# One VectorE instruction for every second unit's scores, and one block for front end and attention

## The chip, the cores and the metric

The kernel runs on one core of a Trainium2 chip. The metric is the device time of one execution in microseconds. Matmuls run on TensorE (PE in the profile, PEld its weight loads), copies and elementwise work on VectorE (DVE), ScalarE (ACT) and GpSimd (POOL), and SyncE (SP) issues nearly all DMAs.

## The reference, cut to what matters

Two layers of cross attention and feed-forward run over `x` (32 x 64 rows of 256) with a context of the same size. The part that matters here is the second layer's attention: all 2048 rows attend to all 2048 context rows, 16 heads of 16, with integers in place of queries, keys, values and probabilities.

```python
q = _fq_sym(q, axis=-1); k = _fq_sym(k, axis=-1); v = _fq_sym(v, axis=2)
attn = jnp.einsum('bhqd,bhkd->bhqk', q, k)
attn = jax.nn.softmax(attn.astype(jnp.float32), axis=-1)
attn = _fq_unsigned(attn, axis=-1)          # round(attn / max * 255)
out = jnp.einsum('bhqk,bhkd->bhqd', attn, v)
```

Ahead of it stand a linear attention and a feed-forward layer whose activations are rounded to 8-bit integers row by row, behind it a layer of four experts.

## The kernel before, in words

Three stages follow one another, each a block of instruction streams, one stream per engine; at the end of a block all engines meet in a barrier. `weights` loads and turns weights. `front` goes through the rows in 8 groups of two tiles (a tile is 128 rows) and makes, for the second attention, the keys `kT`, the queries `qT` with their scales `sq`, and the integer values `v_int`. What is left of the last two groups is done in the third stage, by functions called `rest(k)`, one on each engine, between the units of the first block. At the end of `front` SP waits for a memset (L1193) of the slots that hold query tiles and then issues six DMAs (`load_queries`, L278 and L280) for the first two tiles.

`attention_and_experts` does 16 tiles x 16 heads = 256 units. A block (`BODY`) is 32 units, two tiles; the first block is written out, since `rest` is threaded through it, the others are one loop. A unit has 128 queries and 2048 keys:

- TensorE makes the scores as two halves of 1024 keys, each two matmuls of 512 columns into two of the 8 PSUM banks (`scores`, L1657);
- VectorE copies each half to SBUF and takes its maximum in the same instruction (first half L1913, second half L1923, which goes on from the first's maximum); `max_a` counts first halves, `max_b` second halves. The second half of unit u - 1 stands behind the first half of unit u;
- GpSimd makes from the maximum the bias of the exponential (L2031), ScalarE the exponential as bytes with its sum (L1985), SP turns it by a DMA (`turn`, L1611), GpSimd widens the bytes to bf16 five units later (L2040), and TensorE multiplies with the values eight units later (L1751);
- once per tile VectorE divides the output (L1930, L1933).

There are four score buffers (`NS`), so a first half waits for the exponential four units before it (`exp_made`). First halves alternate between banks 0, 1 and banks 4, 5 (only 0, 1 in the first block), second halves are always in banks 2, 3, outputs in 6 and 7. SP's queue is written out unit by unit; `rest(u)` of SP stands ahead of `turn` of unit u, and holds among others the turns of the integers of `rest`: of `zq` (L1618), `hq` (L1623) and `qn` (L1629).

The integers of `rest` on VectorE: at unit 10 `zf` is scaled and rounded (L1863, twice) and brought to bf16 (L1866); at units 18 and 19 the hidden layer's `hq` (L1891), whose scaling ScalarE has done at units 14 and 15 (L1972). The hidden product (L1686) waits for the turn of `zq`, ScalarE's Gelu (L1967) for that product, and unit 10's exponential stands behind the Gelu on ScalarE.

In `front`, for the last group, VectorE rounds the values in two instructions (L957), TensorE turns them, VectorE and ScalarE copy them; VectorE also makes the last `hq` (L940), which SP turns (L454).

## Time and profile before

| | |
|---|---|
| median of 3 runs | 1021.68 us (1019.55 to 1022.50) |
| profiled execution | 1015.24 us, of which 1013.5 us are the span |
| busy over the span | PE 721.3 us, DVE 881.6, ACT 720.4, POOL 649.7 |
| mean granted TensorE clock | 0.876 of full speed |

The span is the time from the first to the last instruction of the profiled execution. Busy time says how long an engine worked, not what it waited for; the rows further down say that. The granted clock is 1.0 at 2.4 GHz and 0.5 at 1.2 GHz.

### The profile page before, as it was taken

How to read it: one execution, taken by the hardware profiler on the slowest of the kernel's cores; microseconds unless marked ns; L12 is line 12 of the kernel's file. 1: busy time of each engine (PE TensorE's matmuls, PEld its weight loads, DVE VectorE, ACT ScalarE, POOL GpSimd, SP SyncE). 2: the span in 40 equal slices, each digit the busy share in tenths (PEclk: the TensorE clock that was granted, in tenths of full speed). 3: DMA queues.
4: the chain of work that ended last, by engine and by line, in shares of the span. 5: the costliest groups of instructions: out<-in, count | busy, mean ns of one | idle time of the engine just before them, and what ended most of it. 6: DMA issues, size and time to landing. Idle time of an engine off the chain costs nothing.

```text
span 1013.5 us, 22141 instructions
## 1 busy us (share of the span) xinstructions
PE 721.3 (71%) x7484; PEld 448.2 (44%) x7573; DVE 881.6 (87%) x1638; ACT 720.4 (71%) x778; POOL 649.7 (64%) x637
## 2 busy tenths in 40 slices
PE   5888889897565666666666666666666666756897
PEld 4677677775322332233233333333323333324797
DVE  2768888889698999899999999999999999996433
ACT  3475555554567767889899899899899889996220
POOL 3323223333145678889889889889889889889100
PEclk9999999998676779688988889888898798799799
DMA  7312343442335649786566566566566565557301
GB/s 265 58 32 50 72 88 83 88 68 40 61 63 84 120 95 200 149 122 121 108 116 123 107 121 120 108 116 123 104 124 117 111 121 113 112 112 132 46 41 42
DMA packets 358536, 103.38 MB, mean 102 GB/s; under 512 B 345670, under 2 KB 356188, under 8 KB 358492
## 3 DMA queue, kind: packets, MB, share of 16 engines
q1 hardware_dynamic: 358288, 102.81, 51.4%
q8 instruction: 23, 0.38, 0.2%
q14 instruction: 21, 0.17, 0.1%
q10 hardware_dynamic: 204, 0.02, 0.0%
HBM read 13.39 MB, written 3.15 MB: 16 GB/s over the span
## 4 chain that ended last, share of the span: by engine, by line
DVE 31%; issue 28%; PE 7%; DMA 3%; POOL 2%; DVEq 1%; ACT 1%; SPq 1%; POOLq 0%; ACTq 0%
DVE s_score L1913 17%; DVE s_score L1923 11%; DMA v1T<-s_prob 3%; PE ps L1332 2%; POOL s_pT L2040 2%; PE ps L1657 1%; PE ps L1291 1%; PE ps L1342 1%; PE ps L1751 1%; ACT s_prob L1985 1%; PE ps L1316 1%; DVE qT L1418 0%; DVE qT L1432 0%; DVEq L1911 0%; SPq L1611 0%
## 5 line engine op out<-in xcount | busy, mean ns | idle before, releaser
L1985 ACT ACTIVATE s_prob<-s_score,s_bias,sq_tile 128x2048 uint8<-128x2048 f32 x256 | 535.9, 2093 | 86.7 <-POOL s_bias L2031 76.0
L1657 PE MATMUL ps<-kT,v1T 128*128 128x512 bf16 x942 | 345.7, 447 | 227.5 <-DVE s_score L1923 199.3
L2040 POOL TENSOR_SCALAR s_pT<-v1T 128x2048 bf16<-128x2048 uint8 x256 | 486.0, 1899 | 24.7 <-DMA v1T<-s_prob 4.4
L1923 DVE TENSOR_SCALAR_CACHE_REDUCE s_score<-ps,s_smax 128x1024 f32<-128x1024 f32 x256 | 327.5, 1279 | 1.4 <-PE ps L1657 1.4
L1913 DVE TENSOR_SCALAR_CACHE_REDUCE s_score<-ps 128x1024 f32<-128x1024 f32 x256 | 312.2, 1220 | 14.3 <-PE ps L1657 7.3
L1657 PEld LDWEIGHTS ps<-kT,v1T 128*128 128x128 bf16 x1024 | 62.6, 99 | 369.0 <-DVE s_score L1923 348.5
L1751 PEld LDWEIGHTS ps<-x_all,s_pT 128*128 128x128 bf16 x4096 | 148.7, 100 | 91.2 <-issue 39.3
L1751 PE MATMUL ps<-x_all,s_pT 128*128 128x16 bf16 x4096 | 145.9, 172 | 6.7 <-POOL s_pT L2040 6.7
L2031 POOL TENSOR_SCALAR s_bias<-s_smax,sq_tile 128x1 f32<-128x1 f32 x256 | 67.7, 265 | 81.8 <-DVE s_score L1923 33.2
L1169 POOL TENSOR_SCALAR f_k<-f_k 128x512 bf16<-128x512 f32 x8 | 4.9, 618 | 75.9 <-DVE f_k L1046 75.9
L1985 ACT ACTIVATION_READ_ACCUMULATOR s_prob<-s_score,s_bias,sq_tile 128x1 f32 x256 | 47.8, 187 | 0.0
L513 PE MATMUL ps<-f_ctxT,early 128*128 128x256 f32 x128 | 32.3, 399 | 2.4 <-ACT f_ctxT L749 2.4
L1418 DVE TENSOR_TENSOR qT<-ps,qT 128x1024 f32<-128x1024 f32 (+1 forms) x4 | 4.9, 1225 | 32.8 <-PE ps L1291 25.1
L1472 POOL TENSOR_SCALAR s_veps<-s_mv 128x4 f32<-128x4 f32 x4 | 0.9, 230 | 50.0 <-DVE s_mv L1426 48.2
L1332 PE MATMUL ps<-qT,late 128*128 128x128 f32 x256 | 31.9, 287 | 0.8 <-ACT qT L1390 0.8
L1332 PEld LDWEIGHTS ps<-qT,late 128*128 128x128 f32 x256 | 31.8, 204 | 1.4 <-issue 1.1
L586 PEld LDWEIGHTS ps<-f_v,f_kp 128*128 128x128 f32 x256 | 30.8, 197 | 1.3 <-issue 0.3
L586 PE MATMUL ps<-f_v,f_kp 128*128 128x68 f32 x256 | 30.3, 278 | 0.0
L556 PE MATMUL ps<-early,f_ctxT 128*128 128x256 f32 x128 | 29.6, 384 | 0.0
L513 PEld LDWEIGHTS ps<-f_ctxT,early 128*128 128x128 f32 x128 | 24.8, 199 | 6.8 <-ACT f_ctxT L749 2.9
L1138 POOL TENSOR_SCALAR f_var_a<-f_mv 128x2 f32<-128x2 f32 x8 | 1.8, 224 | 39.3 <-DVE f_mv L869 39.3
L556 PEld LDWEIGHTS ps<-early,f_ctxT 128*128 128x128 f32 x128 | 23.7, 190 | 3.2
(204 smaller groups left out, 924.3 us busy)
## 6 DMA issues: line engine op xcount, KB each, us to landing
v1T<-qT SPq DMA_DIRECT2D x32, 128.0 KB, 2.8
v1T<-s_prob SPq DMA_TRANSPOSE x256, 3.1
ctx<-in_ctx SPq DMA_DIRECT2D x8, 256.0 KB, 3.2
qT<-in_L_ffn_w SPq DMA_DIRECT2D x2, 1024.0 KB, 6.8
late<-in_L_ffn_gate_up_proj SPq DMA_DIRECT2D x4, 512.0 KB, 5.9
out<-qT SPq DMA_DIRECT2D x4, 512.0 KB, 2.7
x_all<-in_x SPq DMA_DIRECT2D x1, 1792.0 KB, 12.3
x_kept<-x_all SPq DMA_DIRECT2D x4, 256.0 KB, 2.5
```

Source lines behind the costliest of these rows:

```text
L513: last = pe.matmul(dst[:, oc * GR:oc * GR + GR], w[:, c, oc * P:oc * P + P], src[:, c, :], start=(c == 0), stop=(c == KC - 1))
L556: last = pe.matmul(bank(VK[i])[:, n * D:n * D + D], ctxT[:, c, i * P:i * P + P], w[:, c, :], start=(c == 0), stop=(c == KC - 1))
L586: last = pe.matmul(bank((PAIR0, PAIR1)[i] + j // 4)[:, n * (j % 4):n * (j % 4) + n], kp[:, i, j * P:j * P + P], v2[:, i, j].rearrange("p b ...
L1291: last = pe.matmul(self.both(self.OUT)[:, D * i:D * i + D], self.oT[:, c, :].rearrange("p (r e) -> p e r", e=E)[:, i, :], self.keep["wp"][ ...
L1332: last = pe.matmul(self.both((self.GATE, self.UP)[part])[:, cols], self.keep["gu"][:, c, e, n:n + P], self.yT[:, c, e * P:e * P + P], star ...
L1657: last = pe.matmul(bank((home(at), SB)[half] + n), q_tile[:, at.slot(), at.head() // 2, at.head() % 2, :], keep["kT"][:, at.head() // 2, c ...
L1751: last = pe.matmul(bank(O_BANK + v.slot())[:, cols], pT[:, v.k % NV, n, :], keep["v_int"][:, n, cols], start=(n == 0), stop=(n == KB - 1))
L1913: dve.tensor_scalar(score[:, n, 0:HALF], both(home(at)), 1.0, None, ALU.mult, ALU.max, accum_out=smax[:, n, 0:1]).then_inc(max_a, 1)
L1923: dve.tensor_scalar(score[:, n, HALF:ROWS], both(SB), 1.0, smax[:, n, 0:1], ALU.mult, ALU.max, accum_out=smax[:, n, 1:2]).then_inc(max_b, 1)
L1985: act.activation(prob[:, at.k % NP, :], score[:, n, :], ACT.Exp, bias=bias[:, n:n + 1], scale=sq_tile[:, at.slot(), 0, at.head():at.head() ...
L2031: pool.tensor_scalar(bias[:, at.k % NS:at.k % NS + 1], smax[:, at.k % NS, 1:2], sq_tile[:, at.slot(), 1, at.head():at.head() + 1], LN_UNSI ...
L2040: pool.tensor_scalar(pT[:, v.k % NV, :, :].rearrange("p (w j) q -> p w j q", j=2), words[:, v.k % NW, :].bitcast(U8).rearrange("p (w q j) ...
```

## The change

From unit 32 on an even unit's scores are put into four neighbouring banks and copied by one VectorE instruction of 2048 columns (`all_scores`); odd units keep two halves. The banks of odd units alternate, and TensorE fills two banks of the wide instruction as soon as the wide instruction before it is done, the other two when the first half before it is done (`whole_order`). VectorE's order from unit 32 on is: second half of k - 1, all of k, first half of k + 1. In the first block the halves stay in banks 0, 1 and 4, 5, and `rest` uses banks 2, 3 and 7.

The barrier between `front` and the attention goes: both are one block, and each engine waits instead for counters of the front end's last work (`front_over`). SP issues the loads of the first two query tiles inside `front`, ahead of the last group's turns of `hq`; the memset of their slots waits for the first of the two value roundings (`KC + 3`) instead of both and more.

The integers of `rest` (`zf`, `zq`, `hq`) move from VectorE to ScalarE, to units 8, 14 and 15 of its stream; SP's turn of `zq` moves from ahead of unit 8's probabilities to ahead of unit 10's, that of the first `qn` from 12 to 13.

```diff
@@ build
-        front(nc, whole, tensors, ...)
+        block = whole.enter_context(nc.Block(no_gpsimd_drain=True))
+        front(nc, block, whole, tensors, ...)
@@ front
-        block = stack.enter_context(nc.Block())
+        NB = 4
+        keep["front_over"] = [(v_turned, KB // NB), (v_evac, KC + 2), (v_step, 2 * KC + 4),
+                              (made, MADE + PADDED + 1)] + [(t, 16 * G) for t in k3_turned]
@@ front, SP
+                if l + 1 == G:
+                    sp.wait_ge(made, MADE + PADDED + 1)
+                    for i in range(TPG):
+                        sp.wait_ge(q_turned[i], 16)
+                    sp.wait_ge(q_step, 4)
+                    for t in range(2):
+                        load_queries(sp, keep, qT, t, t)
                 if 0 <= a < G:
                     for i in range(TPG):
                         sp.wait_ge(hq_made, TPG * a + i + 1)
...
-            sp.wait_ge(made, MADE + PADDED + 1)
...
-            sp.wait_ge(q_step, 4)
-            for t in range(2):
-                load_queries(sp, keep, qT, t, t)
@@ front, GpSimd
-                    pool.wait_ge(v_step, 2 * KC + 2)
+                    pool.wait_ge(v_step, KC + 3)
                     pool.memset(v1T[:, 0, :], 0.0).then_inc(made, 1)
@@ attention_and_experts
-        SA, SB, O_BANK = (0, 4), 2, 6
+        A_PEELED, B_PEELED, O_BANK = 0, 4, 6
...
-        X_BANK, Y_BANK, Z_BANK = 4, 5, 7
+        X_BANK, Y_BANK, Z_BANK = 2, 3, 7
+        WHOLE, FIRST, SECOND = (0, 2), (4, 0), (0, 4)
...
+        def wait_front_over(eng):
+            for done, n in keep["front_over"]:
+                eng.wait_ge(done, n)
@@ SP, rest
-                if u == 8:
-                    sp.wait_ge(z_step, Z_INT)
+                if u == 10:
+                    sp.wait_ge(late_copied, Z_INT)
@@ TensorE, step
+                elif at.even():
+                    if v.exists():
+                        pe.wait_ge(max_b, at.unit() - 1)
+                        scores(v, before_home(at), (2, 3)).then_inc(sb_mm, 1)
+                    if at.exists():
+                        free, later = whole_order(at)
+                        scores(at, whole_home(at) + free[0], free)
+                        pe.wait_ge(max_a, firsts_before(at))
+                        scores(at, whole_home(at) + later[0], later).then_inc(sb_mm, 1)
+                elif at.exists():
+                    pe.wait_ge(max_b, at.unit() - 1)
+                    scores(at, half_home(at, 0), (0, 1)).then_inc(sa_mm, 1)
                 v = at.before(PV_LAG)
@@ VectorE, rest
-                if k == 10:
-                    dve.wait_ge(z_step, Z_SCALE)
-                    for i in range(TPG):
-                        dve.tensor_scalar(zf[:, i, :], zf[:, i, :], zs[:, REC, i:i + 1], ROUND, ALU.mult, ALU.add
-                                          ).then_inc(z_step, 1)
-                    dve.wait_ge(z_step, Z_ROUND)
-                    dve.tensor_scalar(zq[:, :, :], zf[:, :, :], ROUND, None, ALU.subtract).then_inc(z_step, 1)
...
-                if k in (18, 19):
-                    i = k - 18
-                    dve.wait_ge(late_copied, H_ROUND + i + 1)
-                    dve.tensor_scalar(hq[:, i, :], h[:, i, :], ROUND, None, ALU.subtract).then_inc(h_step, 1)
@@ VectorE, step
+            def all_scores(at):
+                dve.wait_ge(sb_mm, at.unit() + 1)
+                room(at)
+                n = at.k % NS
+                dve.tensor_scalar(score[:, n, :], four(whole_home(at)), 1.0, None, ALU.mult, ALU.max,
+                                  accum_out=smax[:, n, 1:2]).then_inc(max_b, 1)
...
+                elif at.even():
+                    if v.exists():
+                        second_half(v, SECOND[(at.k // 2 + 1) % 2])
+                    if at.exists():
+                        all_scores(at)
+                elif at.exists():
+                    first_half(at, firsts(at))
...
+            wait_front_over(dve)
             steps(dve, OUT_LAG, step, meanwhile)
@@ ScalarE, rest
+                if k == 8:
+                    act.wait_ge(z_step, Z_SCALE)
+                    for i in range(TPG):
+                        act.activation(zf[:, i, :], zf[:, i, :], ACT.Copy, scale=zs[:, REC, i:i + 1], bias=ROUND
+                                       ).then_inc(late_copied, 1)
+                    act.wait_ge(late_copied, Z_INT - 1)
+                    act.activation(zq[:, :, :].rearrange("p i d -> p (i d)"), zf[:, :, :].rearrange("p i d -> p (i d)"),
+                                   ACT.Copy, bias=-ROUND).then_inc(late_copied, 1)
...
                     act.activation(h[:, i, :], h[:, i, :], ACT.Copy, scale=hs[:, REC, i:i + 1], bias=ROUND
                                    ).then_inc(late_copied, 1)
+                    act.wait_ge(late_copied, H_INT[i] - 1)
+                    act.activation(hq[:, i, :], h[:, i, :], ACT.Copy, bias=-ROUND).then_inc(late_copied, 1)
```

## Rows read from the trace of the kernel before

**Rows 1.** Stages: window, length, busy of each engine, granted clock, DMA share, GB/s.
```profile
267.00:380.00 113.00, 73.13 (x596) 35.40 (x606) 106.84 (x186) 76.25 (x73) 61.72 (x65) 0.73 0.46 83
380.00:415.70 35.70, 22.13 (x251) 9.15 (x253) 31.33 (x55) 26.79 (x25) 27.81 (x27) 0.79 0.95 202
...
444.00:907.00 463.00, 308.39 (x3770) 143.27 (x3827) 461.19 (x793) 419.41 (x384) 414.66 (x384) 0.87 0.60 116
```

**Rows 2.** Groups by line, ScalarE, 460 to 900 us: busy, mean ns | idle before.
```profile
L1985 ACT ACTIVATE s_prob<-s_score,s_bias,sq_tile 128x2048 uint8<-128x2048 f32 x183 | 383.2, 2094 | 41.2 <-POOL s_bias L2031 39.1
```

**Rows 3.** Order of time, GpSimd, where it runs behind: start, duration.
```profile
463.56 1.90 POOL L2040 TENSOR_SCALAR s_pT<-v1T 128x2048 bf16<-128x2048 uint8 x1
...
465.90 1.90 POOL L2040 TENSOR_SCALAR s_pT<-v1T 128x2048 bf16<-128x2048 uint8 x1
```

**Rows 4.** Order of time, VectorE and then TensorE, at the higher clock.
```profile
473.44 1.28 DVE L1923 TENSOR_SCALAR_CACHE_REDUCE s_score<-ps,s_smax 128x1024 f32<-128x1024 f32 x1
...
474.65 1.22 DVE L1913 TENSOR_SCALAR_CACHE_REDUCE s_score<-ps 128x1024 f32<-128x1024 f32 x1
...
475.79 1.28 DVE L1923 TENSOR_SCALAR_CACHE_REDUCE s_score<-ps,s_smax 128x1024 f32<-128x1024 f32 x1
...
474.79 0.60 PE L1657 MATMUL ps<-kT,v1T 128*128 128x512 bf16 x2 [0.99 <-DVE s_score L1923]
475.23 0.55 PE L1751 MATMUL ps<-x_all,s_pT 128*128 128x16 bf16 x16
```

**Rows 5.** Order of time, VectorE, the second halves of units 73 and 88.
```profile
485.92 1.28 DVE L1923 TENSOR_SCALAR_CACHE_REDUCE s_score<-ps,s_smax 128x1024 f32<-128x1024 f32 x1
...
521.46 1.28 DVE L1923 TENSOR_SCALAR_CACHE_REDUCE s_score<-ps,s_smax 128x1024 f32<-128x1024 f32 x1
```

**Rows 6.** Order of time, VectorE and then TensorE, at the lower clock.
```profile
489.47 1.22 DVE L1913 TENSOR_SCALAR_CACHE_REDUCE s_score<-ps 128x1024 f32<-128x1024 f32 x1
...
491.97 1.22 DVE L1913 TENSOR_SCALAR_CACHE_REDUCE s_score<-ps 128x1024 f32<-128x1024 f32 x1
...
489.62 1.03 PE L1657 MATMUL ps<-kT,v1T 128*128 128x512 bf16 x2 [0.91 <-DVE s_score L1923]
```

**Rows 7.** Order of time, VectorE, two reductions of 2048 and 1024 elements.
```profile
244.14 2.27 DVE L944 TENSOR_REDUCE f_vmax<-v1T 128x1 f32<-128x2048 f32 x1
...
255.82 1.21 DVE L927 TENSOR_REDUCE hs<-late 128x1 f32<-128x1024 f32 x1
```

**Rows 8.** Order of time, the front end's last work and the first scores.
```profile
252.85 1.23 DVE L957 TENSOR_SCALAR f_kp<-v1T 128x2048 bf16<-128x2048 f32 x1 [0.81 <-ACT v1T L836]
254.67 1.23 DVE L957 TENSOR_SCALAR f_kp<-v1T 128x2048 bf16<-128x2048 f32 x1 [0.59 <-ACT v1T L836]
...
255.96 1.80 POOL L1193 MEMSET v1T<- 128x2048 f32 x1 [7.30 <-DVE f_kp L957]
...
257.44 0.87 DVE L940 TENSOR_SCALAR late<-late 128x1024 bf16<-128x1024 f32 x1
...
259.43 0.69 DVE L940 TENSOR_SCALAR late<-late 128x1024 bf16<-128x1024 f32 x1
...
265.07 0.64 SPq L280 DMA_DIRECT2D sq_tile<-sq  x1
...
267.46 1.22 DVE L1913 TENSOR_SCALAR_CACHE_REDUCE s_score<-ps 128x1024 f32<-128x1024 f32 x1 [6.14 <-PE ps L1657]
```

**Rows 9.** Groups by line, 267 to 380 us, and unit 14's first half in order of time.
```profile
L1891 DVE TENSOR_SCALAR late<-late 128x1024 bf16<-128x1024 f32 x2 | 3.8, 1893 | 0.0
...
L1863 DVE TENSOR_SCALAR early<-early,s_t_zs 128x256 f32<-128x256 f32 x2 | 1.7, 911 | 0.0
L1866 DVE TENSOR_SCALAR early<-early 128x512 bf16<-128x512 f32 x1 | 0.4, 426 | 0.0
...
L1972 ACT ACTIVATE late<-late,hs 128x1024 f32<-128x1024 f32 x2 | 2.3, 1133 | 0.0
...
320.58 1.22 DVE L1913 TENSOR_SCALAR_CACHE_REDUCE s_score<-ps 128x1024 f32<-128x1024 f32 x1 [2.73 <-ACT s_prob L1985]
```

More of the change, by code:

```diff
@@ L159, in build @@
         keep["q_in"] = [whole.enter_context(nc.semaphore(name)) for name in ("q_in_even", "q_in_odd")]
-        front(nc, whole, tensors, ps, bank, bank16, both, keep, v1T, qT, x_rows, ctx_rows, x_kept, L0_ffn_w1, L0_ffn_w2,
+        block = whole.enter_context(nc.Block(no_gpsimd_drain=True))
+        front(nc, block, whole, tensors, ps, bank, bank16, both, keep, v1T, qT, x_rows, ctx_rows, x_kept, L0_ffn_w1, L0_ffn_w2,
               L0_ffn_gamma, L1_xattn_Wq, L1_xattn_bq, L1_xattn_bp)
@@ L294, in due, with front @@
         eng.wait_ge(sem, n)
-def front(nc, whole, tensors, ps, bank, bank16, both, keep, v1T, qT, x_rows, ctx_rows, x_kept, w1, w2, gamma, wq1, bq1, bp):
+def front(nc, block, whole, tensors, ps, bank, bank16, both, keep, v1T, qT, x_rows, ctx_rows, x_kept, w1, w2, gamma, wq1, bq1, bp):
     with ExitStack() as stack:
@@ L407, in x_tile @@
             return x_all[:, bass.ds(TPG * n + i, 1), :].rearrange("p a d -> p (a d)")
-        NB = 4
         def value_blocks(n):
@@ L1482, in gpsimd, with attention_and_experts @@
         self.steps(pool, step)
-def attention_and_experts(nc, whole, tensors, bank, both, keep, qT, o_all, x_kept, wp, gu, dn, out_rows):
+def attention_and_experts(nc, block, whole, tensors, ps, bank, both, keep, qT, o_all, x_kept, wp, gu, dn, out_rows):
     with ExitStack() as stack:
@@ L1653, in _, with scores @@
         def _(pe):
-            def scores(at, half):
-                for n in range(2):
-                    c = HALF * half + 512 * n
-                    last = pe.matmul(bank((home(at), SB)[half] + n), q_tile[:, at.slot(), at.head() // 2, at.head() % 2, :],
-                                     keep["kT"][:, at.head() // 2, c:c + 512], start=True, stop=True)
+            def scores(at, home, blocks):
+                for n in blocks:
+                    last = pe.matmul(bank(home + n - blocks[0]),
+                                     q_tile[:, at.slot(), at.head() // 2, at.head() % 2, :],
+                                     keep["kT"][:, at.head() // 2, 512 * n:512 * n + 512], start=True, stop=True)
                 return last
@@ L1904, in rest, with four @@
                     query_integers(2)
-            def step(at):
-                if at.exists():
-                    dve.wait_ge(sa_mm, at.unit() + 1)
-                    if at.at_least(NS):
-                        dve.wait_ge(exp_made, at.unit() - NS + 1)
-                    n = at.k % NS
-                    dve.tensor_scalar(score[:, n, 0:HALF], both(home(at)), 1.0, None, ALU.mult, ALU.max,
-                                      accum_out=smax[:, n, 0:1]).then_inc(max_a, 1)
+            def four(home):
+                return ps[:, home:home + 4, :].rearrange("p b r -> p (b r)")
@@ new lines, in room, with first_half, second_half @@
+            def room(at):
+                dve.wait_ge(exp_made, at.unit() - NS + 1)
+            def first_half(at, n_first):
+                dve.wait_ge(sa_mm, n_first)
+                if at.at_least(NS):
+                    room(at)
+                n = at.k % NS
+                dve.tensor_scalar(score[:, n, 0:HALF], both(half_home(at, 0)), 1.0, None, ALU.mult, ALU.max,
+                                  accum_out=smax[:, n, 0:1]).then_inc(max_a, 1)
+            def second_half(v, home):
+                dve.wait_ge(sb_mm, v.unit() + 1)
+                dve.wait_ge(max_a, v.k + 1 if v.first() else firsts_of(v))
+                n = v.k % NS
+                dve.tensor_scalar(score[:, n, HALF:ROWS], both(home), 1.0, smax[:, n, 0:1], ALU.mult, ALU.max,
+                                  accum_out=smax[:, n, 1:2]).then_inc(max_b, 1)
```

81 lines of the change are left out of this document (47 added, 34 removed).

## The prediction

> **What bounds the kernel now.** I read the stages first, since a share of busy time over the whole span mixes them [rows 1]. Two stretches matter: the first block of the attention (units 0 to 31, with the remains of the front end between them) and the steady blocks. In both VectorE is busy nearly all the time, 106.8 of 113 us and 461.2 of 463 us; ScalarE and GpSimd have room in the first (76 and 62 us) and little in the second (419 and 415). So the next view is how close the others stand in the steady blocks. ScalarE gives one exponential per unit, 183 in 440 us: 2.404 us per unit, of which the instruction itself has 2.09 [rows 2]. GpSimd has hardly any slack: where it runs behind and waits for nothing, one widening follows another after 465.90 - 463.56 = 2.34 us [rows 3]. VectorE's own cycle comes from the order of time at TensorE's higher clock [rows 4]: from a second half to the next first half 1.21, from a first half to its second half 1.14, together 2.35 per unit. Fifteen units without a tile's output take 521.46 - 485.92 = 35.54, or 2.369 each [rows 5]; the tiles' outputs make it 2.404. What is above 2.35 comes from the lower clock, where one unit took 491.97 - 489.47 = 2.50 [rows 6]. The reader is to see that three engines stand within a few per cent, and that the matmuls decide when VectorE may start.
>
> **Wide scores.** In every pair of units two instructions of 1024 become one of 2048. Its price has no row. Two reductions of 1024 and 2048 elements, 1.21 and 2.27 us, give 1.06 for 1024 more elements [rows 7], so it takes 1.22 + 1.06 = 2.28, and as a next instruction starts 0.08 ahead of an end [rows 4], its slot is 2.20. The other bound is twice a first half's slot, 2.28, if no fixed cost is saved; below 2.20 no row points. I take 2.20, since the reductions are long instructions of the same engine. A pair then costs 1.14 + 1.21 + 2.20 = 4.55 against 4.70.
>
> The Trainium skill's page VectorE: DVE Perf Modes, section on the TRN2 errata, has 120 cycles fixed beside one cycle per element for PSUM sources, at 0.96 GHz: by that, as an estimate, a pair saves 0.125 us where the rows give 0.15, or 13 us where they give 16 over the 106 pairs below.
>
> The wide instruction needs four banks filled, so I follow TensorE through a pair from T, the end of the record of a wide instruction. At the higher clock TensorE starts 0.07 after an end, and two matmuls take 475.23 - 474.79 = 0.44 [rows 4]: second half T + 0.07 to 0.51, the two free banks of the next wide one to 0.95; then it waits for the first half to end (T + 1.14) and fills the other two from 1.21 to 1.65; with 0.20 until VectorE may start, T + 1.85. VectorE is ready at T - 0.08 + 1.14 + 1.21 = T + 2.27: no wait. At the lower clock the record of two matmuls is 1.03 against 0.60 [rows 4, 6], so I take 0.87 for two: 0.94, 1.81, 2.68, readable at T + 2.88. Then the wide instruction ends at T + 5.16, against 2 x 2.50 = 5.00 now. Behind the waiting TensorE stand the probabilities' product and the next first half, which have the whole wide instruction to run in.
>
> The granted clock of 444 to 907 us is 0.87 [rows 1], so the lower level has (1 - 0.87) / 0.5 = 0.26 of the time. Weighted in full a pair would cost 0.74 x 4.55 + 0.26 x 5.16 = 4.71, against 2 x 2.369 = 4.74 now: 0.03 less. But now too the full weight (0.74 x 4.70 + 0.26 x 5.00 = 4.78) overstates: of the 0.08 above 4.70 the rows show 0.04, half. With half of the lower clock's cost a pair is 4.55 + 0.13 x 0.61 = 4.63: 0.11 less. VectorE's stalls behind late exponentials end at about 415 us, at unit 44 (ahead of it VectorE is busy 31.3 of 35.7 us [rows 1]), and what is gained before is lost in them. The 212 units from there are 106 pairs: 3.2 us at full weight, 11.7 at half, 20 at the clock's higher level alone; GpSimd's 2.34 allows (2.404 - 2.34) x 212 = 13.6. With a slot of 2.28 the half weight gives 3.2 too. I take **10.0**, near the half weight, bounds 3.2 and 13.6.
>
> **One block, query tiles ahead of the turns.** Now the engines meet in a barrier after SP has issued six query loads, the last until 265.07 + 0.64 = 265.71; VectorE, done at 261.32 and idle for 6.14, starts at 267.46 [rows 8]. After the change SP issues the loads once the memset of their slots is done, ahead of the last two turns of hidden integers. The memset waits for one of the two value roundings instead of both; these start at 252.85 and 254.67, so the memset moves from 255.96 to 254.14 and ends at 255.94. Six loads took SP at most 265.71 - 261.32 = 4.4, so 256.0 to 260.4 at most, and the first tile's three are through by half of that. The two turns behind them now go out after 260.4, where they went ahead of the loads; they are needed only after the first two score products, which come later still. So the start is set by VectorE's own work, and that gets longer: the moved memset lies under the second rounding. A rounding that started during the memset took 0.87 instead of 0.69 and ended only after it [rows 8]. Taking the same here, the second value rounding starts at 255.94 instead of 254.67, and what follows ends 1.1 later (that rounding's 0.18 comes back): VectorE is done at 262.4 and the first scores follow. That is **5.0** earlier; 6.1 if the memset does not hold VectorE; 4.0 if TensorE's clock and the turns cost one more.
>
> The Trainium skill, page SBUF — State Buffer, section Who interferes with whom, says that a tensor_scalar in a two-port mode and a GpSimd instruction exclude each other for a whole instruction, whichever starts first. That speaks against this edit: by it the start gains 5.0, without it 6.1, and the row of the held rounding agrees with it.
>
> **Integers on ScalarE.** VectorE loses two instructions of 0.91 us, one of 0.43 and two of 1.89 [rows 9]: 1.82 + 0.43 + 3.78 = 6.03, less about 0.08 of overlap each, 5.6. ScalarE gains shorter ones at unit 8 and two like its own 1.13 for 1024 elements at units 14 and 15 [rows 9]. They lie in its idle time of some 36 us in this block; if that cover were gone they would cost 1.4 + 2.3 = 3.7. Later VectorE waits 2.73 for unit 10's exponential [rows 9], which stands behind the hidden product, and that behind the turn of the first integers. SP now issues this turn after that of unit 9's probabilities, two units further back in its queue, so a part of the 2.1 that fall out at unit 10 goes back into that wait: I take 1.0 of them, an estimate between none and all. Sum 5.6 - 1.0 = **4.6**, bounds 3.5 and 5.6. The other moved turns come earlier or are needed later.
>
> **Sum.** 10.0 + 5.0 + 4.6 = 19.6 us. The profiled execution took 1015.24 us for a span of 1013.5, so 995.6; it lies 6.4 below the median of the runs, 1021.68, so I forecast 1021.7 - 19.6 = **1002.1** for a median. About 0.3% (3 us) is what a measurement of this kernel can tell from no change.
>
> **The rivals.**
> 1. *The wide scores save nothing* (no fixed cost saved, or VectorE waits for four banks at both clocks). For it: six matmuls of a pair follow one release. Against: 0.42 us of slack at the higher clock. Then 9.6 come: 1012.
> 2. *No earlier start of the attention*: loads, turns or memset take the barrier's time back. For it: the memset's hold; against: six idle microseconds. Then 14.6: 1007.
> 3. *Slower: TensorE at its lower level.* At a share s of it, weighted in full, the kernel changes by (4.55 + 0.61 s - 4.74) x 106 - 9.6, which is above zero from s = 0.46. It is 0.26 now, but 0.54 in the first block, whose clock is 0.73 [rows 1]. At 0.54 it would be 5 longer, 1027; at s = 1 it would be 35 longer, 1057.
> 4. *GpSimd's 2.34 is reached*: 13.6 + 9.6 = 23.2: 998.5, inside the forecast's own range, 994 to 1008.
>
> **Chances.** Forecast with 4: 0.60. Rival 1: 0.15. Rival 2: 0.12. Rival 3: 0.13, of which 0.05 stays within 0.3%. Faster 0.87, same 0.05, slower 0.08. The range, 993 to 1014, holds the first three: the sum's best end is 13.6 + 6.1 + 5.6 = 25.3 (996.4), its worst 3.2 + 4.0 + 3.5 = 10.7 (1011), and the runs themselves lie up to 2 apart from their median.
>
> **What would show it.** The wide instruction near 2.28; pairs of 4.55 at the higher clock and above 5 at the lower; widenings 2.34 to 2.37 apart over whole tiles; the first scores near 262.5, with no barrier ahead of them; the second value rounding 1.2 late; unit 32 some 9 us earlier. I am wrong if the clock of the steady blocks falls well below 0.87, if the wide instruction waits for TensorE at the higher clock, or if the exponentials of units 10 to 20 hold VectorE.

## The result and the profile after

| | before | after |
|---|---|---|
| median of 6 runs each, us | 1021.33 (1019.55 to 1022.5) | 1025.89 (1022.49 to 1027.54) |
| ratio to the kernel before | 1 | 1.0051 [1.0034, 1.0069] |
| profiled execution, us (its span) | 1015.24 (1013.5) | 1026.1 (1024.4) |

The change makes the kernel slower, by 0.5% or some 5 us; 1002.1 was forecast. Further down, one of the twelve executions of run 4 fell into the chip's slower state (1322.03 us at a granted clock of 0.645); the median there counts it, the ratio does not.

In the kernel after, the first half's reduction has line L1951, the second half's L1959 and the wide one L1971; the exponential is L2059 and the score products are L1676. F(u) and S(u) stand for VectorE's reduction of the first and the second half of unit u, W(u) for the wide one, which does all of unit u. A slot is the time from an instruction's start to the start of the next one, a pair is two units, and the lower level is the granted clock of 0.5.

First the steady stage: window, length, busy of each engine, granted clock, DMA share, GB/s. It answers to the last row of [rows 1].

```profile
444.00:907.00 463.00, 316.61 (x3682) 169.86 (x3740) 443.55 (x585) 409.41 (x377) 405.88 (x377) 0.83 0.59 113
```

ScalarE leaves two records per unit, so 377 of them are 188.5 units in 463 us, 4.91 us a pair; before, 384 made 4.82. VectorE is busy for 443.6 us and no longer for 461.2: work was taken off it, and it waits instead. The clock went from 0.87 to 0.83, a share of the lower level of (1 - 0.83) / 0.5 = 0.34 instead of 0.26. The order of time on VectorE at the higher clock shows one wait, as an answer to [rows 4]:

```profile
440.92 1.22 DVE L1951 TENSOR_SCALAR_CACHE_REDUCE s_score<-ps 128x1024 f32<-128x1024 f32 x1
442.06 0.08 DVE L1951 DVE_READ_ACCUMULATOR s_score<-ps 128x1 f32 x1
442.27 1.28 DVE L1959 TENSOR_SCALAR_CACHE_REDUCE s_score<-ps,s_smax 128x1024 f32<-128x1024 f32 x1
...
443.48 2.29 DVE L1971 TENSOR_SCALAR_CACHE_REDUCE s_score<-ps 128x2048 f32<-128x2048 f32 x1
...
445.69 1.22 DVE L1951 TENSOR_SCALAR_CACHE_REDUCE s_score<-ps 128x1024 f32<-128x1024 f32 x1
```

The wide instruction takes 2.29 and its slot is 445.69 - 443.48 = 2.21, as forecast. But from the first half to the second there are 442.27 - 440.92 = 1.35, where [rows 4] had 1.14. The pair is 1.35 + 1.21 + 2.21 = 4.77. The reason stands in the order: S(k+1) needs the maximum that F(k+1) leaves, and F(k+1) is now the instruction directly ahead. That maximum is out when the accumulator has been read, at 442.14, and S starts 0.13 behind that. In the kernel before, S(u-1) stood behind F(u) and its own maximum was a whole unit old, so it started when the reading of the accumulator began, both at 475.79 (the second half in [rows 4], the reading here):

```profile
475.79 0.09 DVE L1913 DVE_READ_ACCUMULATOR s_score<-ps 128x1 f32 x1
```

At the lower clock (VectorE, then TensorE), as an answer to [rows 6]:

```profile
488.22 2.29 DVE L1971 TENSOR_SCALAR_CACHE_REDUCE s_score<-ps 128x2048 f32<-128x2048 f32 x1
490.43 1.22 DVE L1951 TENSOR_SCALAR_CACHE_REDUCE s_score<-ps 128x1024 f32<-128x1024 f32 x1
491.78 1.28 DVE L1959 TENSOR_SCALAR_CACHE_REDUCE s_score<-ps,s_smax 128x1024 f32<-128x1024 f32 x1
493.35 2.29 DVE L1971 TENSOR_SCALAR_CACHE_REDUCE s_score<-ps 128x2048 f32<-128x2048 f32 x1 [0.27 <-PE ps L1676]
...
490.57 2.74 PE L1676 MATMUL ps<-kT,v1T 128*128 128x512 bf16 x6 [1.22 <-DVE s_score L1971]
```

Six products of 512 columns follow one release and end at 493.31; the wide instruction waits for them, and the pair is 493.35 - 488.22 = 5.13. Over units 48 to 255, from one wide instruction's end to the next, the 38 pairs with next to none of the lower level have a median of 4.77, the 65 with some of it 5.13. In the kernel before these medians are 4.70 (53 pairs) and 4.78 (50 pairs); its 7 pairs wholly at the lower level have 4.85.

The groups of VectorE by line, 444 to 907 us (busy, mean ns | idle before), have both waits: 9.9 us ahead of the second half, 7.2 for TensorE ahead of the wide instruction. Before, the halves had 0.1.

```profile
L1971 DVE TENSOR_SCALAR_CACHE_REDUCE s_score<-ps 128x2048 f32<-128x2048 f32 x94 | 215.0, 2288 | 7.9 <-PE ps L1676 7.2 <-ACT s_prob L2059 0.4
L1959 DVE TENSOR_SCALAR_CACHE_REDUCE s_score<-ps,s_smax 128x1024 f32<-128x1024 f32 x93 | 119.3, 1283 | 9.9
L1951 DVE TENSOR_SCALAR_CACHE_REDUCE s_score<-ps 128x1024 f32<-128x1024 f32 x94 | 114.6, 1220 | 0.0
```

The start of the attention, in order of time on VectorE, GpSimd and SP, answers to [rows 8]:

```profile
262.35 2.35 DVE L961 TENSOR_SCALAR f_kp<-v1T 128x2048 bf16<-128x2048 f32 x1 [0.59 <-ACT v1T L840]
...
270.15 1.22 DVE L1951 TENSOR_SCALAR_CACHE_REDUCE s_score<-ps 128x1024 f32<-128x1024 f32 x1 [0.22 <-issue]
...
261.82 1.80 POOL L1197 MEMSET v1T<- 128x2048 f32 x1 [7.07 <-DVE f_kp L961]
...
263.65 1.41 SPq L279 DMA_DIRECT2D v1T<-qT  x2
```

The barrier's idle time is gone, the memset holds the second value rounding (2.35 instead of 1.23), and from that rounding to the first scores there are 270.15 - 262.35 = 7.80 us, where [rows 8] have 267.46 - 254.67 = 12.79: 5.0 less. Yet the rounding itself stands 7.7 later in this execution. In the first block, SP, ScalarE and VectorE, as an answer to [rows 9]:

```profile
298.04 15.57 SPq L1631 DMA_TRANSPOSE v1T<-s_prob  x5
313.67 1.27 SPq L1638 DMA_TRANSPOSE early<-early  x1
...
303.43 0.63 ACT L2033 ACTIVATE early<-early 128x512 bf16<-128x512 f32 x1
...
317.40 0.69 ACT L2039 ACTIVATE late<-ps,s_t_zs 128x512 f32<-128x512 f32 x1 [7.45 <-PE ps L1706]
...
319.89 1.28 DVE L1959 TENSOR_SCALAR_CACHE_REDUCE s_score<-ps,s_smax 128x1024 f32<-128x1024 f32 x1 [2.40 <-PE ps L1676]
...
325.47 1.23 DVE L1951 TENSOR_SCALAR_CACHE_REDUCE s_score<-ps 128x1024 f32<-128x1024 f32 x1 [4.28 <-ACT s_prob L2059]
```

The integers of z are there at 304.06, and their turn goes out at 313.67, behind the turn of unit 9's probabilities, which waits for a buffer that a widening must free. ScalarE stands 7.45 for the hidden product. The second half ahead of unit 14's first half waits 2.40 for its scores, which stand behind the hidden products on TensorE, where it waited for nothing before, and unit 14's first half waits 4.28 where it waited 2.73: 2.40 + 1.55 = 3.95 more in this block.

### The profile page after: what moved, and what is told of

It is laid out like the page before. It is cut to its first block, busy times and chain, and to the rows that moved or that the text cites. A ratio compares the mean times of both kernels' runs of the same rounds, so it can differ in the third digit from the quotient of the medians.

```text
span 1024.4 us, 22037 instructions
## 1 busy us (share of the span) xinstructions
PE 746.1 (73%) x7484; PEld 489.2 (48%) x7573; DVE 868.9 (85%) x1409; ACT 723.2 (71%) x783; POOL 651.3 (64%) x637
## 4 chain that ended last, share of the span: by engine, by line
issue 28%; DVE 19%; PE 14%; DMA 5%; POOL 3%; ACT 2%; DVEq 1%; SPq 1%; POOLq 0%; ACTq 0%
DVE s_score L1951 9%; PE ps L1676 8%; DVE s_score L1971 5%; DMA v1T<-s_prob 5%; DVE s_score L1959 2%; PE ps L1336 2%; POOL s_pT L2115 2%; ACT s_prob L2059 2%; PE ps L1295 1%; PE ps L1346 1%; PE ps L1320 1%; DVE qT L1422 0%; DVE s_stats L1426 0%; DVE qT L1436 0%; SPq L1631 0%
## 5 line engine op out<-in xcount | busy, mean ns | idle before, releaser
L2059 ACT ACTIVATE s_prob<-s_score,s_bias,sq_tile 128x2048 uint8<-128x2048 f32 x256 | 535.7, 2093 | 89.4 <-POOL s_bias L2106 78.1
L1676 PE MATMUL ps<-kT,v1T 128*128 128x512 bf16 x942 | 343.3, 480 | 203.1 <-DVE s_score L1971 125.9
L1971 DVE TENSOR_SCALAR_CACHE_REDUCE s_score<-ps 128x2048 f32<-128x2048 f32 x112 | 256.2, 2288 | 9.6 <-PE ps L1676 8.7
L1676 PEld LDWEIGHTS ps<-kT,v1T 128*128 128x128 bf16 x1024 | 83.8, 109 | 318.5 <-DVE s_score L1971 125.8
L1959 DVE TENSOR_SCALAR_CACHE_REDUCE s_score<-ps,s_smax 128x1024 f32<-128x1024 f32 x144 | 184.6, 1282 | 17.6 <-PE ps L1676 5.5
L1951 DVE TENSOR_SCALAR_CACHE_REDUCE s_score<-ps 128x1024 f32<-128x1024 f32 x144 | 175.6, 1220 | 6.0 <-ACT s_prob L2059 5.1
L2059 ACT ACTIVATION_READ_ACCUMULATOR s_prob<-s_score,s_bias,sq_tile 128x1 f32 x256 | 47.8, 187 | 0.0
L517 PE MATMUL ps<-f_ctxT,early 128*128 128x256 f32 x128 | 34.8, 422 | 1.6 <-ACT f_ctxT L753 1.6
L590 PEld LDWEIGHTS ps<-f_v,f_kp 128*128 128x128 f32 x256 | 33.7, 212 | 1.4 <-issue 0.3
L590 PE MATMUL ps<-f_v,f_kp 128*128 128x68 f32 x256 | 33.1, 293 | 0.0
```

What stands on the lines that cost most here:

```text
L517: last = pe.matmul(dst[:, oc * GR:oc * GR + GR], w[:, c, oc * P:oc * P + P], src[:, c, :], start=(c == 0), stop=(c == KC - 1))
L590: last = pe.matmul(bank((PAIR0, PAIR1)[i] + j // 4)[:, n * (j % 4):n * (j % 4) + n], kp[:, i, j * P:j * P + P], v2[:, i, j].rearrange("p b ...
L1676: last = pe.matmul(bank(home + n - blocks[0]), q_tile[:, at.slot(), at.head() // 2, at.head() % 2, :], keep["kT"][:, at.head() // 2, 512 * ...
L1951: dve.tensor_scalar(score[:, n, 0:HALF], both(half_home(at, 0)), 1.0, None, ALU.mult, ALU.max, accum_out=smax[:, n, 0:1]).then_inc(max_a, 1)
L1959: dve.tensor_scalar(score[:, n, HALF:ROWS], both(home), 1.0, smax[:, n, 0:1], ALU.mult, ALU.max, accum_out=smax[:, n, 1:2]).then_inc(max_b, 1)
L1971: dve.tensor_scalar(score[:, n, :], four(whole_home(at)), 1.0, None, ALU.mult, ALU.max, accum_out=smax[:, n, 1:2]).then_inc(max_b, 1)
```

## Experiments

Ratios are to runs of the kernel before on the same chip; one hundredth is 10.2 us. Of longer edits the deciding part is shown; banks, counts and, where VectorE's order changes, TensorE's order go with it. My theory was that two things eat the wide scores' gain, the maximum directly ahead and the lower clock's price, and one the integers' gain, the late turn.

**1. Halves again.** From unit 32 on the old order and banks; the rest of the change stays.
```diff
-                elif at.even():
-                    if v.exists():
-                        second_half(v, SECOND[(at.k // 2 + 1) % 2])
-                    if at.exists():
-                        all_scores(at)
-                elif at.exists():
-                    first_half(at, firsts(at))
+                else:
+                    if at.exists():
+                        first_half(at, firsts(at))
+                    if v.exists():
+                        second_half(v, half_home(v, 1))
```


> The changed kernel with every unit's scores again in two halves from unit 32 on, in the order F(u), S(u-1); one block, the two early query tiles and the integers on ScalarE stay. Theory (the wide instruction's order costs, because S now follows its own F and waits for that instruction's maximum: slot F to S 1.36 instead of 1.14, pair 4.77 instead of 4.70, and more at the lower clock): pairs go back to 4.70 at the higher and 4.85 to 4.95 at the lower clock, and the time falls by 8 to 13 us from the changed kernel's 1025.9, to 1013 to 1018, 3 to 8 below the kernel before, which is what the other two parts bring. Rival A (the steady stretch was slow only because the clock's lower level held 0.34 of it instead of 0.26, and that has nothing to do with the order): 1024 to 1027, lower level again near 0.34. Rival B (the other two parts bring nothing): about 1021, equal to the kernel before.

Measured 1014.25 us, 0.9947 [0.9925, 0.9969]. Against 1.0051 the wide scores alone cost some 0.0104, 10.6 us (by the two intervals 3 more or less); the rest of the change brings 5.4.

**2. No dependence.** From unit 32 on a second half takes the maximum of its own scores alone: the kernel leaves out the first half's maximum and the wait for it.
```diff
+                n = v.k % NS
+                if not v.first():
+                    dve.tensor_scalar(score[:, n, HALF:ROWS], both(home), 1.0, None, ALU.mult, ALU.max,
+                                      accum_out=smax[:, n, 1:2]).then_inc(max_b, 1)
+                    return
                 dve.wait_ge(max_a, v.k + 1 if v.first() else firsts_of(v))
-                n = v.k % NS
```


> The changed kernel, but from unit 32 on the second half takes the maximum of its own 1024 scores alone: neither the number from the first half nor the wait for it is there, so the bias of odd units comes from the second half's maximum only (this part of the computation is changed). Banks, order and the wide instruction stay. Theory (S waits for F's maximum): the slot F to S falls from 1.36 to about 1.14, VectorE's pair to 4.55, and GpSimd's two widenings (4.68) become the bound at the higher clock: pair 4.68, at the lower clock below 5.14; the time falls by 8 to 14 us, to 1012 to 1018. Rival A (four banks to fill for the wide instruction): slot 1.14, but the wide instruction starts that much later, pair stays 4.77, time 1024 to 1027. Rival B (clock share alone): slot 1.36 stays, 1024 to 1027.

Measured 1001.3 us, 0.9842 [0.9798, 0.9886], more than expected. VectorE in order of time:

```profile
483.05 1.22 DVE L1951 TENSOR_SCALAR_CACHE_REDUCE s_score<-ps 128x1024 f32<-128x1024 f32 x1
484.19 1.22 DVE L1959 TENSOR_SCALAR_CACHE_REDUCE s_score<-ps 128x1024 f32<-128x1024 f32 x1
485.34 2.29 DVE L1975 TENSOR_SCALAR_CACHE_REDUCE s_score<-ps 128x2048 f32<-128x2048 f32 x1
```

The slot is 1.14 again. The second half without the operand lasts 1.22 and not 1.28, so the pair is 1.14 + 1.15 + 2.21 = 4.50, 0.27 less than 4.77. GpSimd's 4.68 holds over the stage, 4.69 a pair (below), not pair by pair: its widenings follow each other every 2.35 on average, and what VectorE gains on it at the higher clock pays for the waits at the lower, which the expectation had not seen.

**3. The wait kept, the operand dropped.** Here too the kernel leaves out the first half's maximum.
```diff
                 dve.wait_ge(max_a, v.k + 1 if v.first() else firsts_of(v))
                 n = v.k % NS
+                first = smax[:, n, 0:1] if v.first() else None
-                dve.tensor_scalar(score[:, n, HALF:ROWS], both(home), 1.0, smax[:, n, 0:1], ALU.mult, ALU.max,
+                dve.tensor_scalar(score[:, n, HALF:ROWS], both(home), 1.0, first, ALU.mult, ALU.max,
```


> As the kernel without the dependence (the second half takes the maximum of its own scores alone, which changes that part of the computation), but its wait for the count of its own first half stays, so that only the operand is gone. Theory A (the wait for a count that the instruction directly ahead gives costs the 0.2): start of F to start of S stays 1.36, S lasts 1.22 instead of 1.28, pair at the higher clock 4.77 less 0.06, 4.71; one profile near 1015 to 1020. Theory B (reading the operand is what costs): slot 1.14, pair 4.50, near 1000.

```profile
510.84 1.22 DVE L1951 TENSOR_SCALAR_CACHE_REDUCE s_score<-ps 128x1024 f32<-128x1024 f32 x1
511.98 0.08 DVE L1951 DVE_READ_ACCUMULATOR s_score<-ps 128x1 f32 x1
512.19 1.23 DVE L1960 TENSOR_SCALAR_CACHE_REDUCE s_score<-ps 128x1024 f32<-128x1024 f32 x1
513.34 0.08 DVE L1960 DVE_READ_ACCUMULATOR s_score<-ps 128x1 f32 x1
```

The slot is 1.35, the pair 4.71: the wait costs 0.21, the operand 0.06. The one time, 1023.8, lies above the 1015 to 1020 expected.

The Trainium skill, page VectorE: DVE Perf Modes, section The DRAIN you can't avoid, has eight copies that took the same time with a semaphore after each as with one after the last. Carried over to this pair, that would make the second half's wait free; it costs 0.21 here, and the measurement decides. The same section says that a statistic of one instruction, read as an operand by the very next one, comes out stale, and that a semaphore or one instruction in between removes this; the next experiment has both.

**4. The wide instruction between the halves.** Order F(k+1), W(k), S(k+1); the operand and its wait stay. Both halves of a unit use one pair of banks; S(31) is done at the end of the first block.
```diff
-                elif at.even():
-                    if v.exists():
-                        second_half(v, SECOND[(at.k // 2 + 1) % 2])
-                    if at.exists():
-                        all_scores(at)
-                elif at.exists():
-                    first_half(at, firsts(at))
+                elif at.even() and at.exists():
+                    nxt = at.before(-1)
+                    first_half(nxt, firsts(nxt))
+                    all_scores(at)
+                elif at.exists():
+                    second_half(at, half_home(at, 1))
```


> The changed kernel with the order F(k+1), W(k), S(k+1) on VectorE from unit 32 on, so that the wide instruction stands between the two halves of the odd unit and the first half's maximum is 2.3 us old when the second half reads it; both halves use one pair of banks, and S(31) is done at the end of the first block. The computation is whole. Theory (S waits for the maximum just ahead of it): slots 1.14 + 2.21 + 1.21 = 4.55, so GpSimd's 4.68 sets the pair at the higher clock, and the time falls by 8 to 14 us, to 1012 to 1018. Rival A (each pair of banks must be filled inside the one slot ahead, 1.14 to 1.21, which two 512-column products at the lower clock, 0.43 each, and the value product of the unit before fill nearly): no gain at the lower clock, pairs at 5.14 or more, 1020 to 1026. Rival B (the first half now needs room in the score buffer one slot earlier, and waits for the exp of unit k-3): first halves idle on ScalarE, pair at or over 4.77, 1026 or more.

Measured 1015.13 us, 0.9954 [0.9925, 0.9984]: 10 us under the changed kernel, by the order and the banks that go with it. VectorE, first at the higher clock, then at the lower:

```profile
503.70 1.22 DVE L1946 TENSOR_SCALAR_CACHE_REDUCE s_score<-ps 128x1024 f32<-128x1024 f32 x1
504.85 2.28 DVE L1966 TENSOR_SCALAR_CACHE_REDUCE s_score<-ps 128x2048 f32<-128x2048 f32 x1
507.06 1.28 DVE L1954 TENSOR_SCALAR_CACHE_REDUCE s_score<-ps,s_smax 128x1024 f32<-128x1024 f32 x1
508.26 1.22 DVE L1946 TENSOR_SCALAR_CACHE_REDUCE s_score<-ps 128x1024 f32<-128x1024 f32 x1
...
514.33 2.29 DVE L1966 TENSOR_SCALAR_CACHE_REDUCE s_score<-ps 128x2048 f32<-128x2048 f32 x1 [0.28 <-PE ps L1676]
```

The second half reads the maximum and waits for its count as before, and the wide instruction's slot ahead of it is 507.06 - 504.85 = 2.21: the wait is free. The pair is 508.26 - 503.70 = 4.56, the forecast's 4.55. Rival A holds too: at the lower clock the wide instruction waits, and such pairs are 5.05 to 5.14.

**5. The z turn early.** SP's turn of the z integers ahead of unit 8's, not unit 10's.
```diff
-                if u == 10:
+                if u == 8:
                     sp.wait_ge(late_copied, Z_INT)
```


> The changed kernel with one edit: SP's turn of the z tile stands again ahead of the turn of unit 8 instead of unit 10. The integers were made at 304.06, the turn went out at 313.67 behind the turn of unit 9, which waits for a widening. Theory (the place in SP's queue cost the gain of the integers): the turn goes out near 304.5, the wait of the first half of unit 14 falls from 4.28 to 2.7 or less, and the second half's wait for the hidden products goes: 3 to 5 us in all, 1021 to 1023. Rival (the chain of unit 13 and 14 is held by GELU on ScalarE, whatever the turn does): 1025 to 1027, first half of unit 14 still late by the same amount.

Measured 1019.04 us, 1.0002 [0.9973, 1.0032], against the changed kernel's 1.0051: some 5 us; the two intervals just part. The same edit with other orders is below; it gave 6.7 and 3.5 us there (runs 4 and 6, 1 and 7).

**6. Both**, the edits of 4 and 5.


> Order F(k+1), W(k), S(k+1) and the z turn ahead of the turn of unit 8, together. If the two gains add (the order alone 0.9954 of the kernel before, the turn alone 1.0002 against 1.0051 of the changed kernel): 0.990 to 0.993 of the kernel before, 1010 to 1013 where that takes 1020.4. If the earlier turn was worth nothing and the difference of 0.005 was chance: 0.995, as the order alone.

Measured 1008.63 us, 0.9888 [0.9866, 0.9910]; the two gains add.

**7. Halves with the z turn early**, the edits of 1 and 5.


> The change without its wide instruction, with the z turn ahead of unit 8's: halves in the old order, one block, integers on ScalarE. By the pairs of runs so far (turn alone about -5, halves 0.9947): 0.989 to 0.991 of the kernel before. My forecast had these two parts at 9.6 us together, 0.9905. If the turn is worth nothing with halves: 0.995.

Measured 1010.4 us, 0.9913 [0.9883, 0.9944]. SP, ScalarE and VectorE of its first block:

```profile
303.83 1.26 SPq L1638 DMA_TRANSPOSE early<-early  x1
...
309.45 0.69 ACT L2032 ACTIVATE late<-ps,s_t_zs 128x512 f32<-128x512 f32 x1 [3.08 <-PE ps L1706]
...
317.28 1.23 DVE L1946 TENSOR_SCALAR_CACHE_REDUCE s_score<-ps 128x1024 f32<-128x1024 f32 x1 [2.18 <-ACT s_prob L2052]
```

The turn goes out at 303.83, ScalarE stands 3.08 instead of 7.45, unit 14's first half 2.18 instead of 4.28, and the second half ahead of it no longer waits: 2.40 + 2.10 = 4.5 less than in the changed kernel.

**8. The block alone**: the edit of 1, all integers back on VectorE (those of z are shown), z turn ahead of unit 8's.
```diff
+                if k == 10:
+                    dve.wait_ge(z_step, Z_SCALE)
+                    for i in range(TPG):
+                        dve.tensor_scalar(zf[:, i, :], zf[:, i, :], zs[:, REC, i:i + 1], ROUND, ALU.mult, ALU.add
+                                          ).then_inc(z_step, 1)
...
-                if u == 10:
-                    sp.wait_ge(late_copied, Z_INT)
+                if u == 8:
+                    sp.wait_ge(z_step, Z_INT)
```


> One block and the two query tiles loaded ahead of the last turns, alone: halves in the order of the kernel before, the integers of z and hidden back on VectorE, the z turn ahead of unit 8's. My forecast had 5.0 us for this part and 4.6 for the integers; with both, halves in the old order took 0.9947 of the kernel before, that is 5.4 us. If the block gives what the forecast had: 0.995, and the integers on ScalarE with their late turn gave nothing. If the block gives nothing: 1.000, and the 5.4 were the integers'.

Measured 1015.82 us, 0.9962 [0.9938, 0.9985]: the block brings 3.9 us (1.5 to 6.3). With the integers on ScalarE and the late turn it is 0.9947, only 1.5 more and inside the intervals; with the early turn 0.9913, 5.0 more (by the intervals some 1 to 9).

**9. Products repeated**, on top of 6: each second half's products three times over, in the wide instruction's slot.
```diff
+                    for again in range(2):
+                        scores(at, half_home(at, 1), (2, 3))
                     scores(at, half_home(at, 1), (2, 3)).then_inc(sb_mm, 1)
```


> As the kernel with both edits, and from unit 32 on TensorE makes the products of each second half three times over, the same numbers into the same banks, in the 1.2 us of the wide instruction's slot in which it otherwise stands idle (four more products of 512 columns a pair, 0.21 each at the higher clock, 0.43 at the lower); nothing of the result changes. Theory (the lower level follows TensorE's pauses; low stretches cost the pair 0.45, 5.05 to 5.14 instead of 4.56): the lower level's share of the steady stretch falls from 0.33 to below 0.1, pairs go to 4.56 nearly everywhere, the time falls by 8 to 15 us against the same kernel without the repeats. Rival (the lower level comes whatever TensorE does, or because it does much): the share stays near 0.33 or rises, the low pairs grow by up to 1.7 each, and the time rises by 10 to 30 us.

Measured 1000.13 us, 0.9788 [0.9763, 0.9813], the best kernel of this study. The steady stage of it (columns as in [rows 1]), and TensorE's six products, the four repeats among them, which end ahead of the second half that reads them at 506.67:

```profile
444.00:907.00 463.00, 369.32 (x4281) 199.64 (x4341) 460.29 (x619) 432.07 (x397) 428.54 (x397) 1.00 0.62 119
...
504.60 1.47 PE L1676 MATMUL ps<-kT,v1T 128*128 128x512 bf16 x6 [0.15 <-DVE s_score L1948]
```

The granted clock is 1.00 throughout, and 397 records are 198.5 units, 4.66 a pair with the tiles' outputs in it. Two limits lie side by side there: VectorE is busy for 460.3 of the 463 us, and GpSimd's widenings follow each other every 2.34. It was not too much work on TensorE that brought the lower level here: with more work, put into its pauses, the lower level is gone.

The Trainium skill, page TensorE: Matmul & The Clock Gate, section A second HAM failure mode: psum-queue depth-cycling, says of a kernel that went round its PSUM banks that short pauses between groups of matmuls made the clock swing between its two levels. The traces agree: 0.85 in run 6, 1.00 with the pause filled.

**10. The changed kernel with repeats**, of the first half's products.
```diff
                     pe.wait_ge(max_b, at.unit() - 1)
+                    for again in range(2):
+                        scores(at, half_home(at, 0), (0, 1))
                     scores(at, half_home(at, 0), (0, 1)).then_inc(sa_mm, 1)
```


> The changed kernel, order and all, and from unit 32 on the first half's products are made three times over in the wide instruction's slot, as in the run with repeated products. This takes the clock out of the comparison. Theory (two causes: the wait for the count just ahead gives 4.77 for 4.56 at the higher clock, and the lower level's stretches cost a wide pair up to 0.45 more): the lower level's share of the steady stretch falls from 0.35 to below 0.05, pairs are 4.77 (5.29 at a tile's end), the steady stretch from unit 48 to 255 falls from 512.6 to about 501, the time by 9 to 13 us, to 1013 to 1017, 0.993 to 0.997 of the kernel before. Rival (the low stretches cost nothing of their own here): time unchanged at 1.005 of the kernel before.

Measured 1015.36 us, 0.9966 [0.9937, 0.9995]. From the end of unit 48's reduction to that of unit 255: 500.5 us instead of 512.6. Pairs are 4.77 and TensorE lets nobody wait; the second half's wait stays, 10.2 us in the same stage.

**11. Halves with repeats**, the first half's products twice, on top of 7.
```diff
                         pe.wait_ge(max_a, at.unit() - 1)
+                        scores(at, half_home(at, 0), (0, 1))
                         scores(at, half_home(at, 0), (0, 1)).then_inc(sa_mm, 1)
```


> As the run before it (halves in the old order, z turn early) with the first half's products made twice in the steady part. It asks what the clock is worth to the old order, whose pairs at the lower clock are 4.85 and not 5.14. Theory (the lower level costs the halves 0.15 to 0.2 a pair where it holds): share falls to near 0, pairs 4.70 and 5.43, steady stretch about 495 to 497 instead of 500, 2 to 5 us less than without the repeats. Rival (the repeats crowd out the value products, two more products of 0.21 in each 2.35 us): time up by 2 to 10 us.

Measured 1007.72 us, 0.9889 [0.9847, 0.9932], a small step that the intervals don't part from 7; in the profiles units 48 to 255 took 495.6 us and not 500.6.

**12. Repeats from the start**, as 9 and in the first block too.
```diff
                         pe.wait_ge(max_b, v.unit())
+                        scores(v, half_home(v, 1), (2, 3))
                         scores(v, half_home(v, 1), (2, 3)).then_inc(sb_mm, 1)
```


> As the run with repeated products in the order F, W, S and an early z turn (0.9788 of the kernel before), and the second half's products are made twice in the first block too, where the lower level holds 0.47 of the time. Theory (pauses bring the lower level there too): its share in the first block falls to below 0.25 and that block, 107.1 us in that run, by 2 to 5 us; 0.974 to 0.977. Rival (the first block is held by VectorE, ScalarE and the turns, and TensorE's clock is covered): 0.979, block 107.

Measured 1003.48 us, 0.9831 [0.9789, 0.9873]. The lower level's share in the first block fell from 0.47 to 0.29, but the block, from the first scores to the last second half, took 111.7 us and not 107.1. The expectation missed: no gain is seen there. More one profile can't say: in runs 5 and 6, with the early turn and no repeats there either, the block took 110.3 and 108.4.

**13. Further profiles.** Is the front end later by the change, or by chance?


> The kernel before, unedited, for a second profile. If its first profile had an early front end: the second value rounding starts two or more us later than 254.67, and the first scores 12.8 behind it. If the change made the front end later: the rounding starts at 254.7 within a microsecond.

> The kernel before, a third profile, with the same question: rounding at 254.7, or spread over several microseconds as in the changed kernel's variants.

The second value rounding and the first scores of the first of these, and the rounding of the other:

```profile
254.09 1.23 DVE L957 TENSOR_SCALAR f_kp<-v1T 128x2048 bf16<-128x2048 f32 x1 [0.59 <-ACT v1T L836]
...
266.87 1.23 DVE L1913 TENSOR_SCALAR_CACHE_REDUCE s_score<-ps 128x1024 f32<-128x1024 f32 x1 [6.14 <-PE ps L1657]
```
```profile
258.29 1.23 DVE L957 TENSOR_SCALAR f_kp<-v1T 128x2048 bf16<-128x2048 f32 x1 [0.59 <-ACT v1T L836]
```

Three profiles of the kernel before have this rounding at 254.67, 254.09 and 258.29. Two more of the changed kernel, where it was expected between 256 and 265 with first scores 7.8 behind it, have it at 263.06 and 261.35 and first scores 8.1 and 7.8 later. (The four single times are 1014.5 and 1019.8 us before, 1028.4 and 1027.4 after.) Its variants start from 256.2 on. So it varies by several microseconds, and the ranges overlap. Of the 7.7, 6.1 are there ahead of both roundings, at the values' scale (252.5 against 246.5), in stretches that the change does not touch. From there to the rounding the kernel before took 8.2, 8.3 and 10.7, the changed one and its variants 9.8 to 10.7; whether that is the change's own stays open.

The steady stage of the kernels above, 444 to 907 us, one fence each: halves again, no dependence, wide between, wide between with the turn early, changed with repeats, halves with repeats.

```profile
444.00:907.00 463.00, 323.63 (x3840) 144.72 (x3838) 460.89 (x791) 418.65 (x384) 415.15 (x384) 0.85 0.60 115
```
```profile
444.00:907.00 463.00, 343.46 (x3938) 173.11 (x3938) 452.62 (x617) 430.40 (x395) 426.78 (x395) 0.85 0.61 118
```
```profile
444.00:907.00 463.00, 335.98 (x3840) 171.98 (x3840) 447.99 (x601) 419.44 (x385) 414.78 (x385) 0.84 0.60 115
```
```profile
444.00:907.00 463.00, 319.85 (x3790) 171.47 (x3851) 451.11 (x606) 422.45 (x387) 417.85 (x387) 0.85 0.61 116
```
```profile
444.00:907.00 463.00, 371.52 (x4208) 193.48 (x4207) 451.13 (x601) 419.53 (x385) 414.75 (x385) 1.00 0.60 116
```
```profile
444.00:907.00 463.00, 361.03 (x4248) 174.38 (x4248) 461.29 (x799) 422.57 (x387) 418.98 (x387) 1.00 0.61 116
```

ScalarE's counts give 4.82, 4.69, 4.81, 4.79, 4.81 and 4.79 a pair, beside 4.91 for the changed kernel and 4.66 for run 9. With the clock at 1.00, units 48 to 255 take 495.6 us in halves, 500.5 in the changed order and 483.4 with the wide instruction between: the wait alone turns a gain of 12 into a loss of 5. The other 12 us of the changed kernel, 512.6 - 500.5, are the lower clock. Halves pay it too, but only 500.6 - 495.6 = 5.0 (runs 7 and 11). So against halves the changed order stands at -12.2 for the wide instruction, +17.1 for the wait and +7.1 for the lower clock, together +12.0 in these profiles, beside the 10.6 that run 1 gives by whole times.

## Why the prediction was wrong

- **Wide scores, forecast -10.0, measured +10.6.** The step that failed is the slot "from a first half to its second half 1.14". [Rows 4] measure it between halves of different units. The new order puts a unit's two halves side by side, and the second then waits 0.21 (runs 2 to 4). Pair 4.77, not 4.55; with the clock held this is 17 of the 20.6 us.
- **The lower clock, weighted by half.** TensorE's chain was right: a wide instruction readable so late gives 5.16, measured 5.13 to 5.14. But the price now was not 5.00: pairs of halves wholly at the lower level take 4.85. And the half weight came from halves, which hide most of it: their pairs with some of the lower level have 4.78 beside 4.70. Wide pairs with a share of the lower level mostly pay it in full, 5.13 beside 4.77, and its share rose from 0.26 to 0.34. Run 10 prices this at 12 us, 7 more than halves pay. That the lower level goes when TensorE's pauses are filled, runs 9 to 11 show; why its share was larger in this order stays open.
- **Rival 3** named the lower level as the way to a loss, from a share of 0.46 on. The loss came at 0.34, since the wait had already used up the gain at the higher clock. Rival 1 gave the wide scores no gain for other reasons, and these don't hold: the slot is 2.21, and at the higher clock the wide instruction waits for no bank.
- **Rival 4**, GpSimd's 2.34, is where runs 2 and 9 arrive, not the change: 4.69 and 4.66 a pair against 4.68.
- **One block, -5.0**: measured 3.9 (1.5 to 6.3), with 5.0 between rounding and scores as worked out. The memset's hold came too, though the held rounding did not start later but lasted longer, 2.35 instead of 1.23, which is the same 1.1 at its end. Rival 2, no earlier start, did not come.
- **Integers on ScalarE, -4.6**: measured 1.5, within the intervals of nothing. The step that failed is the 1.0 taken for the turn's place. The turn waits not for two turns' time but for the widening that frees a buffer; it went out 9.6 us after its integers, and VectorE's waits grew by 3.95, which leaves 5.6 - 3.95 = 1.65. With the early turn the integers give 5.0.

Of the three signs of being wrong two came: the clock fell to 0.83, and the exponential of unit 10 holds VectorE for 4.28. The slot, the step that cost most, was not among the signs.

## What to carry to other kernels

When an edit reorders instructions, a slot read from the old order holds only if the same pair of instructions stood side by side there; look up what each reads from the one ahead, and put independent work between a reduction and its reader. A queue's wait passes to everything behind it, so a transfer that is moved back in a queue is priced by the waits it is moved behind. Where an order works only at the higher clock, fill the tensor engine's pauses with harmless repeats and look whether the granted clock follows.

## Unexpected of the hardware

An instruction that waits for the count of the reduction directly ahead on its own engine starts 0.21 later than it could (1.35 against 1.14); with one instruction in between the same wait cost nothing (run 4). An operand of one number per partition costs 0.06 on 1024 elements (1.28 against 1.22). And more work on TensorE made the kernel faster: four repeated products a pair raised the granted clock of the steady stage from 0.85 in run 6 to 1.00 in run 9.
